# Two graph layers on 8 cores: plain fp32 for three products and for the first pair of layer 0, with loads, orders and banks laid out anew

## The chip, the cores and the metric

One Trainium2 chip, all 8 of its cores. Each core runs the same program on its own 8 of the 64 graphs. The metric is the device time of the slowest core, in microseconds. The engines of a core are called TensorE (PE; its weight loads PEld), VectorE (DVE), ScalarE (ACT), GpSimd (POOL) and SyncE (SP, which issues the DMAs).

## What is computed

64 graphs of 128 nodes and 256 features go through two layers, each followed by a residual and a layer norm:

```python
def _L0_gnn_ref(neuron_states, adjacency, Wq, Wk, Wv):
    q = jnp.einsum('bnd,ed->bne', neuron_states, Wq)
    k = jnp.einsum('bnd,ed->bne', neuron_states, Wk)
    v = jnp.einsum('bnd,ed->bne', neuron_states, Wv)
    rel = jnp.einsum('bnd,bmd->bnm', q, k)
    rel = adjacency.T[None, :, :] * rel
    rel = rel / jnp.linalg.norm(rel, axis=2, keepdims=True)
    return jnp.einsum('bnm,bmd->bnd', rel, v)

# _L1_gnn_ref: 8 heads of 32
    attn = jnp.einsum('bhnd,bhmd->bhnm', q, k) * scale
    attn = jnp.where(attn_mask[None, None] == 0, -jnp.inf, attn)
    attn = jax.nn.softmax(attn, axis=-1)
    o = jnp.einsum('bhnm,bhmd->bhnd', attn, v).transpose(0, 2, 1, 3).reshape(b, n, d)
    o = o @ w_proj + b_proj
    ln = (o - mu) * jax.lax.rsqrt(var + LN_EPS) * ln_gamma + ln_beta
    return o + ln

x = _layernorm(x + _L0_gnn_ref(x, adj, Wq, Wk, Wv), axis=-1)
x = _layernorm(x + _L1_gnn_ref(x, w_qkv, w_proj, b_proj, gamma, beta, adj), axis=-1)
```

## The kernel before

A core's 8 graphs are handled as 4 pairs; `p` is the pair and `s` the graph in it (S = 2), `c` one of C = 2 blocks of 128 features. The program has no loops on the chip: for each engine the order of all steps is written out by hand as a list of calls at the end of its function, and semaphores, numbered by pair, connect the lists. An engine works strictly down its list, so a step that waits holds up all that stands behind it. PSUM has 8 banks; a table at the head of the kernel (`u_bank`, `score_bank` and so on) says which bank each step of each pair writes, and a TensorE step names, as extra arguments, the semaphores that tell its bank is free again (`take_bank`).

Most products are made to fp32 accuracy by splitting: a tile is rounded into `hi` (ScalarE or GpSimd) and the remainder `lo` is subtracted (VectorE or GpSimd); `split_product` (L672) then runs three products hi*hi, lo*hi, hi*lo in the reduced type fp32r.

Layer 0 works with M = Wq^T Wk, made once in plain fp32 (`make_m`, L699): `m_hi`, `m_lo` are split from its banks. `project_u` makes u = M x for a pair, `split_u` stores it between the blocks of Wv in `wu_hi`/`wu_lo`, and `values_relations(p, s)` makes a graph's values and relations in one product of 384 columns. VectorE masks the relations with the adjacency (`mask_relations`, L522), ScalarE and VectorE split the relations and the values, TensorE transposes the relations, ScalarE sums their squares, GpSimd makes the norms (`relation_norm`, a power of -1/2), `layer0_out` (L746) multiplies relations and values, and VectorE adds it to x (`add_layer0`, L540), takes statistics (L548, L552) and scales (L556). For a deviation GpSimd first adds eps (L329) and then takes the power (L332).

Layer 1: `transpose_x1` (L756), split, `queries`, `keys`, `values`, then `scores(p, s)` (L797) into four banks, one for each head index r of a block. VectorE adds the mask and takes the row maxima (`maxes`, L581), ScalarE the exponentials with their sums (`exps`, L442), VectorE the inverses (L587); VectorE (L591) or GpSimd (L365) normalises; TensorE transposes (`transpose_probs`, L806), ScalarE (L449) or VectorE (L596) copies that back over `prob`; `attend` (L820) makes the attended values, ScalarE and VectorE split them into `v0_hi`, `v0_lo` (L453, L476), and `project_out` (bias at L835, then a split product) makes the projection. VectorE adds the residual (L606), centres (L614), adds the layer norm (L622) and takes statistics; the last scaling, `make_x2`, is ScalarE's (L458) for pairs 0 to 2 and VectorE's (L556) for pair 3. `prob` has two sets of tiles for four pairs.

SyncE issues the loads in the order of its list: the four halves of Wq and Wk first, `xT` of pair 0, Wv, the adjacency, and so on; gamma and beta are spread over the 128 partitions by the DMA, the row of the bias over two.

## Time and profile before

| | us |
|---|---|
| median of 3 runs (lowest and highest) | 104.28 (103.27 to 105.69) |
| profiled execution: span of its slowest core, core 5 | 101.3 |
| spans of the 8 cores in it | 96.9 to 101.3 |
| busy: TensorE, its weight loads | 77.5, 66.8 |
| busy: VectorE, ScalarE, GpSimd | 76.1, 53.4, 50.1 |

The span runs from the first to the last instruction of a core; the time of a run also has what lies around it. A row of the timeline gives start, duration and engine, the line, what is written and read, and in square brackets how long the engine had been idle before it and what ended that. Matmuls are pipelined, so the distance of starts, not the duration, is their pace.

### The profile page before, as it was taken

To read this page: it belongs to the slowest core of one execution; us is meant where nothing else is said; L and a number is where in the kernel's file an instruction comes from. 1 tells how busy PE (TensorE), PEld (TensorE's weight loads), DVE (VectorE), ACT (ScalarE), POOL (GpSimd) and SP (SyncE) were. 2 spreads that over 40 slices of the span, in tenths; PEclk is the share of its full clock that TensorE was granted. 3 is DMA by queue.
4 is the path that set the end of the run, shared out by engine and by line. 5 is a ranking of instruction groups with operands and counts; after the bars stand their busy time and mean duration, and the time that the engine had idled before them with its cause. 6 is when DMAs were issued, how large, how long until landed. Compare 5 with 4: busy or idle time off the path is not lost.

```text
span 101.3 us, 2130 instructions; the slowest of 8 cores (96.9 to 101.3 us)
## 1 busy us (share of the span) xinstructions
PE 77.5 (77%) x678; PEld 66.8 (66%) x678; DVE 76.1 (75%) x291; ACT 53.4 (53%) x201; POOL 50.1 (49%) x93
## 2 busy tenths in 40 slices
PE   5971999996199998489999963999729969969000
PEld 2531999995099997389988952778537868757000
DVE  1006236845985999599987998997999999889941
ACT  5016044500373952248595769799716999652020
POOL 3001999405980743840307004045796488955780
PEclk9998599999755999957999999999999999999985
DMA  1799995672000000000000000000001200030103
GB/s 63 107 272 327 287 242 36 51 248 108 0 0 0 3 0 3 0 6 0 3 0 0 6 0 0 3 0 6 0 0 36 69 2 6 0 104 0 52 26 132
DMA packets 3903, 5.57 MB, mean 55 GB/s; under 512 B 434, under 2 KB 2484, under 8 KB 3892
## 3 DMA queue, kind: packets, MB, share of 16 engines
q1 hardware_dynamic: 3892, 5.44, 20.5%
q8 instruction: 5, 0.08, 0.3%
q14 instruction: 6, 0.05, 0.2%
HBM read 4.39 MB, written 1.05 MB: 54 GB/s over the span
## 4 chain that ended last, share of the span: by engine, by line
PE 23%; DVE 20%; ACT 16%; DMA 13%; POOL 10%; SPq 9%; issue 6%; POOLq 1%
DMA bias_rows<-b_proj 13%; PE bank L672 13%; ACT prob L442 10%; POOL rstd L332 4%; DVE bank L581 4%; POOL prob L365 3%; PE bank L806 3%; DVE stats L548 3%; PE bank L820 2%; SPq L246 2%; PE bank L835 2%; PE bank L756 2%; DVE prob L596 2%; DVE act L540 2%; DVE act L556 2%
## 5 line engine op out<-in xcount | busy, mean ns | idle before, releaser
L442 ACT ACTIVATE prob<-bank,nmax 128x128 f32<-128x128 f32 x64 | 22.9, 400 | 2.5 <-DVE nmax L581 2.5
L365 POOL TENSOR_TENSOR prob<-prob,rinv 128x512 f32<-128x512 f32 x9 | 9.6, 1074 | 14.0 <-DVE rinv L587 14.0
L581 DVE CUSTOM_DVE_ANT_0 bank<-bank,mask_sb 128x128 f32<-128x128 f32 x64 | 16.3, 319 | 0.0
L442 ACT ACTIVATION_READ_ACCUMULATOR prob<-bank,nmax 128x1 f32 x64 | 15.3, 240 | 0.0
L332 POOL TENSOR_TENSOR rstd<-var_eps,mhalf_c 128x1 f32<-128x1 f32 (+1 forms) x20 | 12.6, 631 | 1.6
L806 PE MATMUL bank<-ident,prob 128*128 128x128 f32 x64 | 8.9, 279 | 5.0 <-POOL prob L365 4.1
L806 PEld LDWEIGHTS bank<-ident,prob 128*128 128x128 f32 x64 | 6.8, 141 | 6.6 <-ACT prob L442 3.3
L361 POOL TENSOR_TENSOR act<-act,beta 128x512 f32<-128x512 f32 x4 | 6.0, 1505 | 7.7 <-PE bank L756 7.7
L458 ACT ACTIVATE act<-act,offset,rstd 128x256 f32<-128x256 f32 x6 | 3.6, 605 | 9.8 <-POOL offset L354 9.7
L581 DVE DVE_READ_ACCUMULATOR2_ANT nmax<- 128x1 f32 x64 | 8.8, 137 | 0.0
L329 POOL TENSOR_TENSOR var_eps<-mean_var,eps_c 128x1 f32<-128x1 f32 (+1 forms) x20 | 3.8, 190 | 9.6 <-DVE mean_var L552 9.4
L406 ACT CAST v_hi<-bank 128x256 fp32r<-128x256 f32 x8 | 3.0, 376 | 9.0 <-DVE relm L522 9.0
L672 PE MATMUL bank<-xT_hi,wqk_hi 128*128 128x256 f32 x32 | 7.0, 302 | 0.0
L556 DVE TENSOR_SCALAR act<-act,mean_var,rstd 128x256 f32<-128x256 f32 x10 | 5.1, 539 | 2.4 <-POOL rstd L332 2.4
L672 PE MATMUL bank<-xT_hi,wqk_lo 128*128 128x256 f32 x32 | 6.7, 291 | 0.0
L672 PE MATMUL bank<-xT_lo,wqk_hi 128*128 128x256 f32 x32 | 6.6, 290 | 0.0
L548 DVE BATCH_NORM_STATS2 stats<-act 128x6 f32<-128x256 f32 x16 | 6.3, 413 | 0.1
L476 DVE TENSOR_TENSOR v_lo<-bank,v_hi 128x256 fp32r<-128x256 f32 (+1 forms) x12 | 5.9, 497 | 0.5 <-ACT v_hi L406 0.4
L672 PE MATMUL bank<-xT_hi,m_hi 128*128 128x256 f32 x16 | 4.0, 335 | 2.5 <-ACT m_hi L386 2.5
L281 POOL TENSOR_SCALAR xT_hi<-xT_sb 128x512 fp32r<-128x512 f32 x3 | 1.9, 628 | 8.1 <-DMA xT_sb<-xT 8.1
L476 DVE TENSOR_TENSOR xT_lo<-xT_sb,xT_hi 128x512 fp32r<-128x512 f32 x1 | 0.7, 693 | 6.8 <-ACT xT_hi L382 6.8
L476 DVE TENSOR_TENSOR wu_lo<-bank,wu_hi 128x512 fp32r<-128x512 f32 x4 | 2.8, 692 | 3.7 <-ACT wu_hi L401 3.6
(100 smaller groups left out, 238.5 us busy)
## 6 DMA issues: line engine op xcount, KB each, us to landing
xT_sb<-xT SPq DMA_DIRECT2D x4, 256.0 KB, 7.1
act<-x SPq DMA_DIRECT2D x4, 256.0 KB, 11.0
out<-act SPq DMA_DIRECT2D x8, 128.0 KB, 1.7
wqkv_sb<-w_qkv SPq DMA_DIRECT2D x1, 768.0 KB, 8.1
wq_sb<-wq SPq DMA_DIRECT2D x2, 128.0 KB, 3.1
wk_sb<-wk SPq DMA_DIRECT2D x2, 128.0 KB, 3.3
wv0T_sb<-wv0T SPq DMA_DIRECT2D x1, 256.0 KB, 5.4
beta<-beta SPq DMA_DIRECT2D x2, 128.0 KB, 13.2
```

Of the source, the lines that this page charges most:

```text
L329: nc.gpsimd.tensor_tensor(var_eps[i][p][:, graphs], mean_var[i][p][:, graphs, 1], eps_c[:, graphs], ALU.add).then_inc(var_eps_done, 1)
L332: nc.gpsimd.tensor_tensor(rstd[i][p][:, graphs], var_eps[i][p][:, graphs], mhalf_c[:, graphs], ALU.pow).then_inc(rstd_done, 1)
L361: nc.gpsimd.tensor_tensor(act[p][:], act[p][:], beta2[:], ALU.add).then_inc(x1b_done, 1)
L365: nc.gpsimd.tensor_tensor(prob[p][:, r], prob[p][:, r], rinv[p][:, r].unsqueeze(2).to_broadcast([N, J, N]), ALU.mult).then_inc(prob_done[p ...
L442: last = nc.scalar.activation(prob[p][:, r, j], bank[score_bank[p][r]][:, j * N:(j + 1) * N], ACT.Exp, bias=nmax[p][:, r, j:j + 1], scale= ...
L458: nc.scalar.activation(act[p][:, s], act[p][:, s], ACT.Identity, bias=offset[p][:, s:s + 1], scale=rstd[2][p][:, s:s + 1]).then_inc(x2_don ...
L476: return nc.vector.tensor_tensor(lo, full, hi.bitcast(fp32), ALU.subtract)
L548: nc.vector.bn_stats(stats[i][p][:, s], y).then_inc(stats_done[i][s], 1)
L556: return nc.vector.tensor_scalar(act[p][:, s], act[p][:, s], mean_var[i][p][:, s, 0:1], rstd[i][p][:, s:s + 1], ALU.subtract, ALU.mult)
L581: last = nc.vector.tensor_tensor_reduce(out=score, in0=score, in1=mask_sb[:], scale=1.0, scalar=LARGEST, op0=ALU.add, op1=ALU.min, accum_o ...
L672: last = nc.tensor.matmul(out_, l, r, start=(open_group and n == 0 and c == 0), stop=(n == 2 and c == C - 1))
L806: last = nc.tensor.transpose(bank[pT_bank[p][r]][:, j * N:(j + 1) * N], prob[p][:, r, j], ident[:])
```

## The change

M's four loads become two (Wq's and Wk's half of one block in one tile `wqk0_sb`), the layer-1 weights come in two loads (`wqk1`, `wv1w`) and gamma and beta already spread by the host (`vectors`). M is copied to SBUF in fp32 (`m_sb`) by VectorE and ScalarE, and split from there. Pair 0 of layer 0 is computed with plain fp32 products (`project_u0`, `first_values`, `first_relations`), and so are the relations' product of all pairs (`layer0_out`) and the projection (`project_out`); the splits of these operands are gone. Eps enters as a third, constant triple behind the six numbers that the statistics instruction writes, so that the aggregate's variance already holds it, and GpSimd's addition is gone. The scale of the scores moves from the weights into the maxima (`scale=-SCALE`, mask of -1e30). x1 + beta goes into a tile of its own (`x1b`), `prob` has four sets, and the lists of all engines and the bank tables are new. GpSimd normalises 15 of 16 blocks (9 before) and scales two of the last rows; VectorE copies more of q, k and v, ScalarE 14 of 16 transposed blocks (8 before).

```diff
-            for e in range(C):
-                sp.dma_start(wq0_sb[:, e], wq0[:, e]).then_inc(wqk0_loaded[e], DMA)
-                sp.dma_start(wk0_sb[:, e], wk0[:, e]).then_inc(wqk0_loaded[e], DMA)
...
+            load_wqk0(0); load_wqk0(1); load_xT(0); load_wv0T(); load_adj(); load_xT(1); load_x(0); load_xT(2)
+            load_xT(3); load_wqk1(); load_x(1); load_wv1w(); load_vectors(); load_bias(); load_wproj(); load_x(2)
...
+                nc.gpsimd.memset(stats[:, :, :, 6:8], 0.0).then_inc(pool_consts, 1)
+                nc.gpsimd.memset(stats[:, :, :, 8:9], EPS * D).then_inc(pool_consts, 1)
...
+            def o_deviation(p, s):
+                pool.wait_ge(mean_var_done[1][s], p + 1)
+                nc.gpsimd.tensor_tensor(rstd[:, 1, p, s:s + 1], mean_var[:, 1, p, s, 1:2], mhalf_c[:, 0:1],
+                                        ALU.pow).then_inc(rstd1_done[s], 1)
...
+            def take_u0():
+                dve.wait_ge(u_made, 1)
+                nc.vector.tensor_copy(flat(u0_sb[:]), bank[u_bank[0]][:]).then_inc(u0_done, 1)
...
+            def plain_product(out_, operands):
+                for c in range(C):
+                    l, r = operands(c)
+                    last = nc.tensor.matmul(out_, l, r, start=(c == 0), stop=(c == C - 1))
+                return last
...
+            def project_u0(*freed):
+                take_bank(freed)
+                pe.wait_ge(xT_loaded[0], DMA)
+                for c in range(C):
+                    pe.wait_ge(m_done[c], 1)
+                for u in range(C):
+                    last = plain_product(bank[u_bank[0]][:, u * S * N:(u + 1) * S * N], lambda c: (
+                        m_sb[:, c, u * 128:(u + 1) * 128], xT_sb[0][:, c].rearrange("p s n -> p (s n)")))
+                last.then_inc(u_made, 1)
...
                 for s in range(S):
-                    pe.wait_ge(v0_lo_done[s], p + 1)
-                    if s == 0:
-                        pe.wait_ge(relm_lo_done, p + 1)
-                    for n, (rel, v) in enumerate(((relm_hi, v0_hi), (relm_lo, v0_hi), (relm_hi, v0_lo))):
-                        last = nc.tensor.matmul(bank[o0_bank[p]][:, s * D:(s + 1) * D], rel[p][:, s], v[p][:, s],
-                                                start=(n == 0), stop=(n == 2))
+                    last = nc.tensor.matmul(bank[o0_bank[p]][:, s * D:(s + 1) * D], relm[p][:, s], v0[p][:, s],
+                                            start=True, stop=True)
                 last.then_inc(o0_made, 1)
...
-                split_product(bank[pr_bank[s][p]][:, 0:D],
-                              lambda c: (oT(v0_hi, c), wp_hi[:, c]),
-                              lambda c: (oT(v0_hi, c), wp_lo[:, c]),
-                              lambda c: (oT(v0_lo, c), wp_hi[:, c]),
-                              [(oT_lo_done, p + 1)], open_group=False).then_inc(pr_made[s], 1)
+                pe.wait_ge(oT_done[p], 1)
+                for c in range(C):
+                    last = nc.tensor.matmul(bank[pr_bank[s][p]][:, 0:D], v0[p][:, s, c * N:(c + 1) * N], wproj_sb[:, c],
+                                            start=False, stop=(c == C - 1))
+                last.then_inc(pr_made[s], 1)
```

How the lists move is shown at three places. TensorE, from the warm-up to u of pair 0, before (bank0 and bank1 hold M, then bank2 receives u):

```order
L694 MATMUL bank0<-zeros 128x512 x6
L699 MATMUL bank0<-wk0_sb,wq0_sb 128x256
L699 MATMUL bank1<-wk0_sb,wq0_sb 128x256
L699 MATMUL bank0<-wk0_sb,wq0_sb 128x256
L699 MATMUL bank1<-wk0_sb,wq0_sb 128x256
L672 MATMUL bank2<-xT_hi0,m_hi 128x256 x2
L672 MATMUL bank2<-xT_lo0,m_hi 128x256 x2
L672 MATMUL bank2<-xT_hi0,m_lo 128x256 x2
```

The same place now, and on to u of pair 1 (L693 is the plain product, L701 the split one):

```order
L725 MATMUL bank0<-wqk0_sb 128x256
L725 MATMUL bank1<-wqk0_sb 128x256
L693 MATMUL bank0<-xT_sb0,m_sb 128x256 x4
L693 MATMUL bank1<-wv0T_sb,xT_sb0 128x256 x4
L693 MATMUL bank0<-u0_sb,xT_sb0 128x128 x4
L701 MATMUL bank2<-xT_hi1,m_hi 128x256 x2
L701 MATMUL bank2<-xT_hi1,m_lo 128x256 x2
```

Twelve split products of u become four plain ones that read M and x as they are; the values and the relations of pair 0 are separate plain products. Next VectorE, from the addition of layer 0 to x of pair 0 on, before:

```order
L540 SCALAR_TENSOR_TENSOR act0<-bank1,rnorm0,act0 128x256 x2
L507 CAST bias_hi2<-bias_rows 2x256
L510 SCALAR_TENSOR_TENSOR bias_split<-bias_hi2,ident,bias_rows 2x256
L548 BN_STATS stats00<-act0 128x6 x2
L522 TENSOR_TENSOR relm2<-bank3,adj_sb 128x128
L552 BN_AGGR mean_var00<-stats00 128x2 x2
L522 TENSOR_TENSOR relm1<-bank4,adj_sb 128x128
```

VectorE now, from the first scaling of x1 of pair 0 to the two operations on the bias:

```order
L573 TENSOR_SCALAR act0<-act0,mean_var,rstd 128x256 x2
L484 TENSOR_TENSOR wu_lo0<-bank4,wu_hi0 128x2x2x128
L484 TENSOR_TENSOR wqk_lo<-wqk1_sb,wqk_hi 128x2x256
L544 TENSOR_TENSOR relm2<-bank2,adj_sb 128x128
L555 SCALAR_TENSOR_TENSOR act1<-bank1,rnorm1,act1 128x256 x2
L484 TENSOR_TENSOR xT_lo0<-bank4,xT_hi0 128x512
L518 CAST bias_hi2<-bias_rows 2x256
L524 SCALAR_TENSOR_TENSOR bias_split<-bias_hi2,ident,bias_rows 2x256
L544 TENSOR_TENSOR relm3<-bank0,adj_sb 128x128
```

The bias went from ahead of pair 0's statistics to behind the split of its transposed x1 (`xT_lo0`). Last ScalarE, around the first scaling of an output block (`act0`), before:

```order
L442 ACTIVATE prob0,rsum2<-bank2,nmax2 128x128 x4
L453 CAST v0_hi1<-bank0 128x512
L442 ACTIVATE prob0,rsum2<-bank5,nmax2 128x128 x4
L458 ACTIVATE act0<-act0,offset0,rstd20 128x256
L449 COPY prob0<-bank2 128x512
L442 ACTIVATE prob1,rsum3<-bank4,nmax3 128x128 x4
```

ScalarE now, around its last exponentials:

```order
L451 ACTIVATE prob3,rsum3<-bank2,nmax3 128x128 x4
L458 COPY prob2<-bank7 128x512
L458 COPY prob2<-bank4 128x512
L458 COPY prob2<-bank1 128x512
L451 ACTIVATE prob3,rsum3<-bank0,nmax3 128x128 x4
L467 ACTIVATE act0<-act0,offset,rstd 128x256
```

The scaling stood ahead of all exponentials of pair 3 and now stands behind them.

## Rows read from the trace of the kernel before

**Rows 1.** Timeline, VectorE and ScalarE: ends of the stages, one wait.

```profile
43.77 0.28 DVE L581 CUSTOM_DVE_ANT_0 bank<-bank,mask_sb 128x128 f32<-128x128 f32 x1
44.93 0.37 ACT L442 ACTIVATE prob<-bank,nmax 128x128 f32<-128x128 f32 x1
76.75 0.60 ACT L458 ACTIVATE act<-act,offset,rstd 128x256 f32<-128x256 f32 x1 [3.04 <-POOL offset L354]
84.33 0.49 ACT L442 ACTIVATE prob<-bank,nmax 128x128 f32<-128x128 f32 x1
98.76 0.41 DVE L556 TENSOR_SCALAR act<-act,mean_var,rstd 128x256 f32<-128x256 f32 x1 [0.44 <-POOL rstd L332]
```

**Rows 2.** Stretches: length; PE, PEld, DVE, ACT, POOL busy; granted clock, DMA.

```profile
9.77:43.77 34.00, 28.80 (x200) 27.44 (x201) 23.76 (x56) 12.43 (x38) 20.80 (x27) 0.85 0.32 77
43.77:80.30 36.53, 31.14 (x338) 27.20 (x338) 34.27 (x180) 27.82 (x123) 14.41 (x22) 0.96 0.02 6
80.30:84.67 4.37, 3.59 (x55) 3.22 (x54) 4.17 (x16) 4.37 (x26) 3.57 (x7) 1.00 0.09 30
44.93:84.67 39.74, 33.57 (x385) 29.25 (x385) 37.28 (x186) 31.70 (x148) 17.53 (x28) 0.98 0.02 8
84.67:99.17 14.50, 8.14 (x76) 6.29 (x76) 12.30 (x38) 5.64 (x12) 10.46 (x30) 0.96 0.11 38
```

**Rows 3.** Timeline, TensorE: second half of M, and the first u.

```profile
6.10 1.13 PE L699 MATMUL bank<-wk_sb,wq_sb 128*128 128x256 f32 x4 [0.22 <-DMA wk_sb<-wk]
9.77 0.55 PE L672 MATMUL bank<-xT_hi,m_hi 128*128 128x256 f32 x1 [2.54 <-ACT m_hi L386]
```

**Rows 4.** Timeline: the bias on VectorE, and a transposition behind it.

```profile
23.93 0.71 DVE L507 CAST bias_hi<-bias_rows 2x256 fp32r<-2x256 f32 x1 [2.59 <-DMA bias_rows<-b_proj]
24.67 1.45 DVE L510 SCALAR_TENSOR_TENSOR bias_split<-bias_hi,ident,bias_rows 2x256 fp32r<-2x256 f32 x1
27.36 0.48 PE L735 MATMUL bank<-ident,relm 128*128 128x128 f32 x1 [2.92 <-DVE relm L522]
```

**Rows 5.** Timeline: subtractions of two SBUF tiles on GpSimd and VectorE.

```profile
16.82 1.30 POOL L286 TENSOR_TENSOR xT_lo<-xT_sb,xT_hi 128x512 fp32r<-128x512 f32 x1
17.20 1.20 DVE L476 TENSOR_TENSOR relm_lo<-relm,relm_hi 128x256 fp32r<-128x256 f32 x1 [0.20 <-ACT relm_hi L411]
28.51 0.41 DVE L476 TENSOR_TENSOR relm_lo<-relm,relm_hi 128x256 fp32r<-128x256 f32 x1
```

**Rows 6.** Timeline, TensorE: starts of plain fp32 and of split products.

```profile
6.42 0.59 PE L699 MATMUL bank<-wk_sb,wq_sb 128*128 128x256 f32 x2
6.64 0.59 PE L699 MATMUL bank<-wk_sb,wq_sb 128*128 128x256 f32 x2
...
13.14 0.40 PE L672 MATMUL bank<-xT_lo,m_hi 128*128 128x256 f32 x2
13.38 0.40 PE L672 MATMUL bank<-xT_hi,m_hi 128*128 128x256 f32 x2
...
15.14 0.51 PE L672 MATMUL bank<-wu_hi,xT_hi 128*128 128x384 f32 x2
15.48 0.51 PE L672 MATMUL bank<-wu_hi,xT_lo 128*128 128x384 f32 x2
```

**Rows 7.** Groups by line and shape: count | busy us, mean ns | idle before.

```profile
L365 POOL TENSOR_TENSOR prob<-prob,rinv 128x512 f32<-128x512 f32 x9 | 9.6, 1074 | 14.0 <-DVE rinv L587 14.0
L591 DVE TENSOR_TENSOR prob<-prob,rinv 128x512 f32<-128x512 f32 x7 | 5.3, 770 | 0.1
L596 DVE COPY prob<-bank 128x512 f32<-128x512 f32 x8 | 5.2, 673 | 0.0
L449 ACT COPY prob<-bank 128x512 f32<-128x512 f32 x8 | 4.6, 660 | 0.0
L329 POOL TENSOR_TENSOR var_eps<-mean_var,eps_c 128x1 f32<-128x1 f32 x16 | 3.0, 189 | 3.2 <-DVE mean_var L552 3.1
L797 PE MATMUL bank<-kT,qT 32*128 32x128 f32 x128 | 5.3, 289 | 0.3 <-issue 0.2
```

More of the change, by code:

```diff
@@ L51, in sb, with sb_pairs @@
             return ctx.enter_context(nc.sbuf_tensor(name, shape, dt))
-        def sb_pairs(name, shape, dt=fp32, sets=PAIRS):
-            tiles = [sb(f"{name}{b}", shape, dt) for b in range(sets)]
-            return [tiles[p % sets] for p in range(PAIRS)]
+        def sb_pairs(name, shape, dt=fp32):
+            return [sb(f"{name}{p}", shape, dt) for p in range(PAIRS)]
         def sem(name):
@@ new lines, in make_m @@
+            def make_m(e):
+                pe.wait_ge(wqk0_loaded[e], DMA)
+                for a in range(C):
+                    last = nc.tensor.matmul(bank[m_bank[a]][:, 0:D], wqk0_sb[:, e, 0, a * 128:(a + 1) * 128],
+                                            wqk0_sb[:, e, 1], start=(e == 0), stop=(e == C - 1))
+                    if e == C - 1:
+                        last.then_inc(m_made, 1)
+            def project_u0(*freed):
[7 more added lines that the diff above has]
+                last.then_inc(u_made, 1)
```

798 lines of the change are left out of this document (408 added, 390 removed).

## The prediction

> **What bounds the kernel now.** I read the page first: no engine is full over the span; TensorE and VectorE lead, ScalarE and GpSimd are busy about half of it. So the time is made by stages with different limits, and I cut the span where the work changes: layer 0 up to the first row maximum of the softmax (43.77 us), the softmax from the first to the last exponential (44.93 to 84.67), and the tail up to the last VectorE instruction (99.17) [rows 1]. The table by stretches gives each stage's load [rows 2].
>
> In the first stage TensorE is busy 28.80 of 34.00 us, at a mean granted clock of 0.85 [rows 2]: with levels of 1 and 0.5 that is some 10 us of 34 at 1.2 GHz. Two idle spells stand before such stretches: 2.54 us until M's rounded copy is there (9.77), and 2.92 us until a relation matrix is masked (27.36) [rows 3, 4]. The second has a cause far away: VectorE waits 2.59 us for the row of the bias, then spends 0.71 and 1.45 us on it, and everything of layer 0 is queued behind [rows 4].
>
> In the softmax stage VectorE is the full engine: 34.27 of 36.53 us up to its last maximum at 80.30. ScalarE has 31.70 us of work in 39.74 and waits 8.0 [rows 2]; 3.04 of these stand before the first scaling of an output row block, with exponentials queued behind it [rows 1]. In the tail VectorE is busy 12.30 of 14.50 [rows 2].
>
> **The change, part by part.**
>
> *Start.* M's product still ends at 7.23 (6.10 + 1.13) [rows 3]. Its four loads become two, in the same place at the head; TensorE waited only 0.22 us for the last of them [rows 3], so I take no gain. Now M is copied in fp32 by two engines at once (about 0.4 us, like the VectorE operation of 128x256 at 28.51 [rows 5], and a hand-over: 7.8) and pair 0's u is computed from it without any split; before, u began at 9.77. I count 2.0 us and a shorter idle spell (about 0.6 us, estimated from the copy, in place of 2.54).
>
> *What a plain product costs.* M's own product is plain fp32: one product of 256 columns is two instructions, and the starts at 6.42 and 6.64 are 0.22 us apart, so 0.44 us. A split product is three instructions, each 0.12 us apart (two from 13.14 to 13.38), so 0.36 us; with 384 columns one takes 0.175 us (15.14 to 15.48) [rows 6]. So plain fp32 saves TensorE nothing: 0.08 us more per product, 8 products for the relations (+0.6) and 16 for the projection (+1.3). What it saves is the splitting on the other engines.
>
> *First stage after.* TensorE's list from u of pair 0 to the scores of pair 0, at full clock: u and v of pair 0, 8 products (3.5); its relations, 4 of 128 columns, taken at half price (0.9); u of pairs 1 to 3, 36 instructions (4.3); values and relations of pairs 1 to 3, 36 of 384 columns (6.3); relations' products of pairs 0 to 2 (2.6); transposes (14 at about 0.12: 1.7); queries and keys (24: 2.9); scores (1.3, a quarter of their group [rows 7]). Together 23.5. From 7.8 that is 31.3 if nothing waits. In the same stretch TensorE now idles 5.2 us [rows 2]. After, the bias no longer stands in VectorE's way (its two operations come after the split of x1 of pair 0, with 2.2 us at the most, behind which only queries wait), so I take 3 us of waits, bounds 0 and 5.2. Scores at 34.3, first maximum at 34.8, against 43.77: 9.0 us earlier.
>
> *Softmax after.* VectorE gives away six normalisations (0.770 each), six copies of transposed probabilities (0.673) and four subtractions of the attended values; it gains five bank copies and one [rows 7]: 4.6 + 4.0 + 2.7 less 4.0, so about 7.3 us less from the first maximum to the end. Its pair-0 work of layer 1 is also put behind most maxima. So VectorE no longer sets the pace; ScalarE does. Between its first and last exponential it had 18 other instructions; now 16 (five more copies of probabilities; two q and k, two v, one attended value and two scalings fewer), so 31.70 less two at 0.6, 30.5. Its waits: the scalings now stand behind the last exponential, so the 3.04 goes, and with VectorE less loaded I take 4 of the 8.0, bounds 0 and 8.0. Stage: 1.2 from first maximum to first exponential as now, then 34.5 instead of 39.74.
>
> GpSimd takes the six normalisations at 1.074 instead of 0.770 [rows 7]: 0.3 us of latency each, 1.8 if all lay on the path; I count them as part of the 4 us of waits. The Trainium skill (GPSIMD Engine Reference, 4.1 Engine selection) says to keep elementwise work of two inputs on VectorE, GpSimd being about twice as slow; by that the six would cost 4.6 us of latency, where the rows give 1.4 times and 1.8 us.
>
> *Tail after.* Constants in the statistics take away the addition of eps, 0.19 us each [rows 7], on the path about three times: 0.5 less. Two subtractions of attended values go: 1.3 less. The plain projection of pairs 2 and 3 adds 0.6. Layer 1 of pairs 0 and 1 now lies almost wholly behind the last maximum on VectorE, where before pair 0's was done by then: up to 4 us of work, of which I let 2 reach the end (VectorE had 2.2 us free in the tail). 14.50 becomes 15.3; bounds 13 and 17.
>
> *Elsewhere at nothing.* Loads of x, of layer 1's weights and of the vectors: the last things needed in layer 0 are needed at 25 us or later, and now even the bias, issued near the end, had landed by 23.9 [rows 4]; if that cover were gone, the start of pairs 2 and 3 would move by as much. Splits of w_proj and pair 0 that vanish were beside TensorE's work.
>
> **Sum**, against the profiled span of 101.3: 34.8 + 1.2 + 34.5 + 15.3 = 85.8, and 2.1 from the last VectorE instruction to the end (99.17 to 101.3 [rows 1]), 87.9. The median of the runs, 104.28, lies 3.0 above that span, so the forecast is 91.0. A second way agrees: VectorE had 50.7 us of work from first maximum to end (34.27, 4.17 and 12.30 [rows 2]); 43.4 after, with its present 4.7 us of waits from 34.8 gives 82.9, below the 85.8, so ScalarE's path decides.
>
> **Rivals.** (a) The waits stay: the new order only moves them, ScalarE waits 8.0 and TensorE 5.2 as today. For it: each of the two stages has a chain through all four engines, and less work does not shorten a chain. Against it: the two largest waits have single causes that the new order removes. 91.0 + 4.0 + 2.2 = 97.2.
>
> (b) GpSimd and VectorE block each other. At 17.20 a subtraction of two SBUF tiles took 1.20 us, against 0.41 at 28.51, while a GpSimd subtraction ran to 18.12 [rows 5]. After, GpSimd normalises 15 times instead of 9, and VectorE still has the eight additions of layer 1 and one normalisation of this kind after the first maximum: 9 x 0.8 = 7.2 us if each meets one, on an engine that is full in the tail. 98.2. Against it: the later additions stand after the last normalisation. The Trainium skill (SBUF — State Buffer, Who interferes with whom) says that a VectorE instruction with two SBUF inputs and a GpSimd instruction that reads SBUF exclude each other; the trace agrees, 1.20 against 0.41.
>
> (c) Slower: TensorE runs layer 0 at 1.2 GHz. The list of 23.5 us would take 47.0, and the time would be 114.5. It decides at 13.3 us, the distance to today: from 57% of the list at half clock on. For it: some 10 us of this stage are at half clock now. Against it: those stretches follow idle spells of 2.54 and 2.92 us, and after M I see none as long.
>
> (d) The change doesn't do what it says: plain fp32 frees the other engines, but the work freed was beside TensorE, and only the removal of the two stalls counts. Then layer 0 still shortens, which is (a).
>
> (e) Better: ScalarE almost never waits; 91.0 - 4.0, with TensorE at 1 us of waits: 85.
>
> **How the numbers follow.** Forecast (88 to 95) 0.57; (a) with (d) 0.20; (b) 0.09; (c) 0.03; (e) 0.11. The likeliest gives 91.0. With 0.18 outside (half of (e), (c), and what of (a) and (b) comes together), the range is 87.0 to 97.5. A measurement of this kernel tells about 2% from no change, 102.2 us. Only (a) and (b) together with part of (c) reach it: faster 0.92, same 0.05, slower 0.03.
>
> **What would show it.** Right: u of pair 0 starts by 8.2, the granted clock of layer 0 near 1, first maximum at 32 to 37, last exponential ends at 67 to 74, no VectorE wait for the bias; ScalarE the fullest engine between the exponentials. Wrong: a first maximum after 40 (then TensorE's waits or clock), ScalarE waits of 8 or more (a), layer-1 additions of 1 us (b), or a tail over 18 us, where I would have sent too much of VectorE's work to the end.

## The result and the profile after

The changed kernel runs in 86.83 us (median of 4, 85.47 to 87.81), the kernel before in 104.98 beside it: ratio 0.827, 95% interval 0.809 to 0.845. The forecast was 91.0 with a range of 87.0 to 97.5: the direction held, and the time lies just under the range. The ratios below leave out disturbed executions (the cores of one die held to a lower clock, or a time over 1.5% above the fastest), and the medians hold them all.

The head of the page, the granted clock by slices, and the chain of waits, of the slowest core (5, as before) in an execution of 86.60 us:

```profile
span 84.5 us, 2026 instructions; the slowest of 8 cores (82.7 to 84.5 us)
...
PE 73.8 (87%) x654; PEld 61.8 (73%) x654; DVE 65.3 (77%) x273; ACT 51.1 (61%) x196; POOL 44.3 (52%) x73
...
PEclk9999999999999999999999999999999999999955
...
PE 58%; DVE 12%; DMA 12%; issue 6%; SPq 3%; ACT 3%; POOL 1%; POOLq 1%; DVEq 0%
```

VectorE has 65.3 us of work instead of 76.1, and TensorE is at full clock up to the tail. The table by stretches (columns as in [rows 2]): first u to first maximum, first to last exponential, the rest:

```profile
9.00:35.20 26.20, 24.93 (x184) 22.47 (x184) 20.26 (x51) 12.35 (x38) 9.03 (x13) 1.00 0.31 100
36.31:66.68 30.37, 30.37 (x342) 27.09 (x341) 28.97 (x168) 30.10 (x144) 20.59 (x23) 1.00 0.01 2
66.68:82.35 15.67, 10.83 (x111) 8.01 (x109) 14.22 (x46) 6.22 (x14) 12.55 (x28) 0.93 0.15 51
```

Against [rows 2]: the first stretch is 7.8 us shorter, at a clock of 1.00 instead of 0.85, with GpSimd at 9.03 instead of 20.80 us. The middle one, the softmax stage, is 30.37 instead of 39.74 us, and in it ScalarE works 30.10 and waits 0.27 where it waited 8.0. The tail is 1.2 us longer. From the timeline, M and the first u, the bias, and the ends of the stages:

```profile
4.50 3.78 PE L725 MATMUL bank<-wqk_sb 128*128 128x256 f32 x8 [0.58 <-DMA wqk_sb<-wqk]
9.00 1.97 PE L693 MATMUL bank<-xT_sb,m_sb 128*128 128x256 f32 x8 [0.72 <-DVE m_sb L491]
...
27.83 0.27 DVE L518 CAST bias_hi<-bias_rows 2x256 fp32r<-2x256 f32 x1
28.14 0.47 DVE L524 SCALAR_TENSOR_TENSOR bias_split<-bias_hi,ident,bias_rows 2x256 fp32r<-2x256 f32 x1
...
35.20 0.28 DVE L607 CUSTOM_DVE_ANT_0 bank<-bank,mask_sb 128x128 f32<-128x128 f32 x1
```

They answer [rows 3], [rows 4] and the first of [rows 1]: the bias is waited for no longer and takes 0.7 us instead of 2.2, the first maximum comes at 35.20 instead of 43.77. M ends later on this core, at 8.28 instead of 7.23.

So the time splits into 35.20 to the first maximum, 1.11 to the first exponential, 30.37, 15.67, 2.15 to the end of the span, and 2.1 around it: 86.6. The forecast had 34.8, 1.2, 34.5, 15.3, 2.1 and 3.0. One term is far off, the softmax stage by 4.1 us, and one by 0.9, what lies around the span.

### The profile page after: what moved, and what is told of

Its sections match the earlier page's. It is cut to its first block, busy times and chain, and to the rows that moved or that the text cites. A ratio compares the mean times of both kernels' runs of the same rounds, so it can differ in the third digit from the quotient of the medians.

```text
span 84.5 us, 2026 instructions; the slowest of 8 cores (82.7 to 84.5 us)
## 1 busy us (share of the span) xinstructions
PE 73.8 (87%) x654; PEld 61.8 (73%) x654; DVE 65.3 (77%) x273; ACT 51.1 (61%) x196; POOL 44.3 (52%) x73
## 4 chain that ended last, share of the span: by engine, by line
PE 58%; DVE 12%; DMA 12%; issue 6%; SPq 3%; ACT 3%; POOL 1%; POOLq 1%; DVEq 0%
PE bank L701 25%; DMA xT_sb<-xT 12%; PE bank L890 9%; PE bank L861 9%; PE bank L875 5%; PE bank L853 4%; DVE act L573 3%; PE bank L887 3%; PE bank L802 2%; DVE stats L563 2%; PE bank L813 1%; DVE act L555 1%; SPq L239 1%; DVE v L641 1%; DVE act L649 1%
## 5 line engine op out<-in xcount | busy, mean ns | idle before, releaser
L358 POOL TENSOR_TENSOR prob<-prob,rinv 128x512 f32<-128x512 f32 x15 | 15.7, 1061 | 3.4 <-DVE rinv L614 3.3
L327 POOL TENSOR_TENSOR rstd<-mean_var,mhalf_c 128x2 f32<-128x2 f32 x4 | 2.8, 694 | 12.4 <-DVE mean_var L569 12.4
L890 PE MATMUL bank<-wproj_sb,v 128*128 128x256 f32 x32 | 9.0, 405 | 0.0
L458 ACT COPY prob<-bank 128x512 f32<-128x512 f32 x14 | 8.2, 683 | 1.3 <-PE bank L861 1.2
L322 POOL TENSOR_TENSOR rnorm<-ssq,mhalf_c 128x2 f32<-128x2 f32 x4 | 2.9, 719 | 9.4 <-ACT bank L428 9.4
L701 PE MATMUL bank<-xT_hi,wqk_hi 128*128 128x256 f32 x32 | 6.9, 299 | 0.0
L890 PEld LDWEIGHTS bank<-wproj_sb,v 128*128 128x128 f32 x32 | 5.4, 189 | 1.4
L701 PE MATMUL bank<-xT_hi,wqk_lo 128*128 128x256 f32 x32 | 6.4, 282 | 0.0
L701 PE MATMUL bank<-xT_lo,wqk_hi 128*128 128x256 f32 x32 | 6.4, 283 | 0.0
L353 POOL TENSOR_TENSOR x1b<-act,vectors_sb 128x512 f32<-128x512 f32 x4 | 5.6, 1411 | 0.0
L701 PEld LDWEIGHTS bank<-xT_hi,wqk_hi 128*128 128x128 f32 x32 | 5.0, 190 | 0.6 <-DVE xT_lo L484 0.4
L331 POOL TENSOR_TENSOR rstd<-mean_var,mhalf_c 128x1 f32<-128x1 f32 x8 | 4.4, 550 | 1.9 <-DVE mean_var L569 1.9
L701 PEld LDWEIGHTS bank<-xT_lo,wqk_hi 128*128 128x128 f32 x32 | 5.0, 191 | 0.0
```

The costliest lines, as they stand in the source:

```text
L331: nc.gpsimd.tensor_tensor(rstd[:, 1, p, s:s + 1], mean_var[:, 1, p, s, 1:2], mhalf_c[:, 0:1], ALU.pow).then_inc(rstd1_done[s], 1)
L353: nc.gpsimd.tensor_tensor(x1b[p][:], act[p][:], vectors_sb[:, 1].unsqueeze(1).to_broadcast([N, S, D]), ALU.add).then_inc(x1b_done, 1)
L358: nc.gpsimd.tensor_tensor(prob[p][:, r], prob[p][:, r], rinv[p][:, r].unsqueeze(2).to_broadcast([N, J, N]), ALU.mult).then_inc(softmax_ste ...
L458: nc.scalar.copy(flat3(prob[p][:, r]), bank[pT_bank[p][r]][:]).then_inc(softmax_step[p][r], 1)
L701: last = nc.tensor.matmul(out_, l, r, start=(n == 0 and c == 0), stop=(n == 2 and c == C - 1))
L890: last = nc.tensor.matmul(bank[pr_bank[s][p]][:, 0:D], v0[p][:, s, c * N:(c + 1) * N], wproj_sb[:, c], start=False, stop=(c == C - 1))
```

## Experiments

**Theory.** ScalarE's 8.0 us of waits hung on a full VectorE (34.27 of 36.53 us [rows 2]). The change took the load away, so the waits went almost to nothing, not to half. **Rivals:** the four sets of probabilities did it; the scalings moved behind the exponentials did it. The trace before does not decide it: 3.04 of the 8.0 us stand before the first scaling [rows 1], 2.54 before exponentials that lack their maxima, 1.35 before a copy of keys and 1.11 before attended values:

```profile
49.19 0.59 ACT L430 COPY kT<-bank 128x512 f32<-128x512 f32 x1 [1.35 <-PE bank L672]
...
56.29 0.37 ACT L442 ACTIVATE prob<-bank,nmax 128x128 f32<-128x128 f32 x1 [1.77 <-DVE nmax L581]
...
59.04 0.37 ACT L442 ACTIVATE prob<-bank,nmax 128x128 f32<-128x128 f32 x1 [0.77 <-DVE nmax L581]
```

Open beside this: which engine bounds that stage now, whether M can end earlier, whether GpSimd and VectorE still hold each other up, and what the bias had cost. The stage is taken below from the start of the first exponential to the start of the last, 30.02 us in the changed kernel.

### What made ScalarE wait

Six normalisations go back to VectorE, each behind its inverses:

```diff
-            inverses(0, 2); mean_variance(0, 3, 1); ...
+            inverses(0, 2); normalise(0, 2); mean_variance(0, 3, 1); ...
```

(and so for (0,0), (0,1), (0,3), (1,1) and (1,3)).

> Six normalisations (all of pair 0, two of pair 1) go from GpSimd back to VectorE, each right behind its inverses, at 0.77 us each: 4.6 us more on an engine that is busy 28.97 of the 30.37 us between first and last exponential. Theory: the 8.0 us that ScalarE waited in the kernel before came of a full VectorE, whose maxima were late; then ScalarE's waits in this stage come back, from 0.3 to 3 or more, and the time is 2.5 to 4.5 us more. Rival: it was the new order and the four sets of probabilities that took the waits away; the shorter way (0.77 for 1.07 us and no handing over) makes up for the load, VectorE's layer-0 work of pair 3 moves back a little, and it is 0 to 1 us more.

Measured 91.65 us, ratio 0.876 (0.870 to 0.881) against 0.821 (0.816 to 0.826) for the changed kernel unedited. The stage, and ScalarE's two longest waits in it:

```profile
35.84:71.00 35.16, 30.44 (x340) 26.85 (x339) 34.46 (x173) 30.31 (x142) 13.89 (x16) 1.00 0.01 2
...
44.17 0.37 ACT L451 ACTIVATE prob<-bank,nmax 128x128 f32<-128x128 f32 x1 [1.28 <-DVE nmax L607]
...
61.15 0.37 ACT L451 ACTIVATE prob<-bank,nmax 128x128 f32<-128x128 f32 x1 [1.65 <-DVE nmax L607]
```

The stage is 5.1 us longer, and the time grew by about 5.7 us (from the two ratios), more than the 2.5 to 4.5 expected. VectorE is full again (34.46 of 35.16), ScalarE's work is nearly unchanged (30.31) and it waits 4.85 us, 4.1 of them for maxima. VectorE's work grew by 5.7 us, more than six times 0.77, because some of its operations met GpSimd's: one normalisation took 1.57 us where the others took 0.69, and two scalings 1.69 where they had taken 0.81. So about 1.8 us of the 5.7 is such meetings and the rest the load itself.

```profile
56.46 1.57 DVE L618 TENSOR_TENSOR prob<-prob,rinv 128x512 f32<-128x512 f32 x1
```

With four sets and late scalings in place the waits are back, so neither rival keeps them away by itself. Whether the light VectorE would do it without them was not run. The rivals alone, in the kernel before:

```diff
-        prob = sb_pairs("prob", [N, R, J, N], sets=2)
+        prob = sb_pairs("prob", [N, R, J, N])
...
-                if p >= 2:
-                    scalar.wait_ge(oT_made, p - 1)
```

> The kernel before with four sets of probabilities instead of two, so that no exponential of pairs 2 and 3 waits for attended values. If the two sets made ScalarE wait in the kernel before: 1 us less or more. If VectorE's fullness did (34.27 of 36.53 us): within 0.5 us of the kernel before.

104.73 us beside 104.60, ratio 1.004 (1.000 to 1.009): nothing. And the scalings:

```diff
-            ... exps(2, 1); make_x2(0, 0); take_pT(2, 0)
-            exps(3, 0); make_x2(0, 1); take_pT(2, 3); ... exps(3, 3); take_v1(3)
+            ... exps(2, 1); take_pT(2, 0)
+            exps(3, 0); take_pT(2, 3); ... exps(3, 3); make_x2(0, 0); make_x2(0, 1); take_v1(3)
```

> The kernel before with ScalarE's two scalings of pair 0's output moved from ahead of the last exponentials to behind them; at the first of the two ScalarE stood for 3.04 us. If that wait set the last exponential (84.3): it ends 2 to 3 us earlier and the time is 1.5 to 3 us less. If VectorE, whose last maximum ends at 80.3, sets the pace: ScalarE waits at another place, the last exponential moves by less than 1.2 us and the time by less than 1.

104.68, ratio 0.995 (0.986 to 1.005). ScalarE's timeline (core 0) shows where the 3.04 us of [rows 1] went:

```profile
73.66 0.59 ACT L449 COPY prob<-bank 128x512 f32<-128x512 f32 x1 [2.19 <-PE bank L806]
```

The next instruction in ScalarE's list waits 2.19 us instead, for transposed probabilities. The last exponential comes 1.15 us sooner after the first (38.25 us on this core, 39.40 in [rows 1], both at a granted clock of 0.97), but the last VectorE instruction does not: 54.05 us after the first exponential, 54.24 before. The prediction had counted the removal of the 3.04 as a reason for fewer waits; alone it is worth nothing that can be measured.

### Which engine bounds the softmax stage now

The records show TensorE busy in all 30.02 us and ScalarE in 29.75, and the chain of waits runs through TensorE alone there:

```profile
by line: PE bank L701 41.2%; PE bank L861 19.5%; PE bank L890 14.0%; PE bank L853 10.9%; PE bank L875 6.7%; PE bank L887 4.1%; PE bank L802 2.8%; PE bank L813 1.4%
```

Less work on TensorE (without the low passes of layer 1's values):

```diff
-                    last = split_product(bank[v1_bank[p]][:, s * D:(s + 1) * D],
-                                         lambda c: (xT_hi[p][:, c, s], wv1_hi[:, c]),
-                                         lambda c: (xT_hi[p][:, c, s], wv1_lo[:, c]),
-                                         lambda c: (xT_lo[p][:, c, s], wv1_hi[:, c]))
+                    last = plain_product(bank[v1_bank[p]][:, s * D:(s + 1) * D],
+                                         lambda c: (xT_hi[p][:, c, s], wv1_hi[:, c]))
```

> The changed kernel without the two low passes of layer 1's values (one pass of three; 8 TensorE instructions less per pair, 24 of them between the first and the last exponential: 2.9 us at 0.12 each). In the trace after, TensorE and ScalarE are both full there (30.37 and 30.10 of 30.37 us). TensorE alone the bound: that stage is 2.5 to 2.9 us shorter. Both the bound: ScalarE, with 30.1 us of work, holds it; 0.2 to 1.2 us shorter in this stage, and some 0.5 more before the first exponential where a pair's values lie there. ScalarE alone: nothing in this stage.

84.72 us, ratio 0.812 (0.806 to 0.817). Its stage, and below it the stage of the changed kernel unedited:

```profile
34.58:64.78 30.20, 28.36 (x316) 24.13 (x315) 29.65 (x167) 29.81 (x143) 20.59 (x22) 1.00 0.01 2
```

```profile
36.31:66.33 30.02, 30.02 (x339) 26.81 (x338) 28.76 (x167) 29.75 (x142) 20.32 (x22) 1.00 0.01 2
```

TensorE's busy time falls by 1.7 us and the stage does not get shorter (30.20). The 0.6 us won lie in the tail, where pair 3's values stand (16.02 us from the last exponential's start to the end of the last VectorE instruction before, 15.22 now). The run also holds a new meeting with GpSimd, a normalisation of 1.62 us on VectorE instead of 0.69, which may hide part of the gain. Then less work on ScalarE, which copies back half of each block and leaves the other half untransposed:

```diff
-                nc.scalar.copy(flat3(prob[p][:, r]), bank[pT_bank[p][r]][:]).then_inc(softmax_step[p][r], 1)
+                nc.scalar.copy(flat3(prob[p][:, r])[:, 0:256], bank[pT_bank[p][r]][:, 0:256]).then_inc(softmax_step[p][r], 1)
```

> The changed kernel in which ScalarE copies back only the first half of each transposed block of probabilities (14 copies of 256 columns instead of 512, about 0.27 us less each, 10 or 11 of them between the first and last exponential: 2.8 us of ScalarE; the other half of the block keeps untransposed values). ScalarE alone the bound: the stage is 2.3 to 2.8 us shorter. Both: TensorE holds it, 0 to 0.6 us shorter. TensorE alone: 0 to 0.3.

Ratio 0.820 (0.814 to 0.825), the same as the changed kernel. The stage on core 4, and the copies in it by shape:

```profile
34.56:63.93 29.37, 29.37 (x336) 26.24 (x335) 28.00 (x165) 28.30 (x142) 20.05 (x20) 1.00 0.01 3
...
L458 ACT COPY prob<-bank 128x256 f32<-128x256 f32 x10 | 3.6, 395 | 0.9 <-PE bank L861 0.8
```

ScalarE has 1.45 us less to do; the stage is 0.65 us shorter, and the copies wait 0.9 us, most of it for TensorE's transposes. But the time is the same, because the tail is longer by as much. From the first exponential to the end of the last VectorE instruction, in the changed kernel, with ScalarE's edit and with TensorE's:

```profile
36.31:82.35 46.04, 41.20 (x451) 35.09 (x449) 43.18 (x213) 36.33 (x155) 33.14 (x50) 0.97 0.06 19
...
34.56:80.60 46.04, 41.19 (x451) 35.07 (x449) 43.06 (x213) 34.02 (x155) 33.45 (x50) 1.00 0.06 19
...
34.58:80.00 45.42, 38.68 (x419) 31.31 (x417) 43.58 (x213) 36.28 (x155) 33.63 (x50) 1.00 0.06 19
```

Both edits together:

> Both of the two: without the low passes of layer 1's values on TensorE, and only half of each transposed block copied on ScalarE. If TensorE and ScalarE bound the softmax stage together, this alone gives more than the sum of the two single edits: 2 to 3 us less, until VectorE (28.97 of 30.37 us) is full. If one engine bounds it alone, it gives what the better of the two single edits gives.

84.92 us, ratio 0.812 (0.808 to 0.816), and this stage:

```profile
34.86:64.30 29.44, 27.52 (x312) 23.49 (x311) 28.89 (x165) 28.17 (x142) 19.95 (x20) 1.00 0.01 2
```

The stage is no shorter than with ScalarE's edit alone, and the stretch to the last VectorE instruction, 45.41 us, no shorter than with TensorE's alone. So ScalarE's list sets when the last exponential comes, by 0.65 us at the most, as forecast. It does not set the end: that moved with TensorE's work and not with ScalarE's, as the chain has it, and other engines stand 0.62 us behind TensorE. Which of them comes next was not settled; VectorE has 28.89 of the 29.44 us. The last run of this group moves one copy from ScalarE to VectorE, in the faster version of the next section:

```diff
-            ... take_pT(1, 2); take_pT(1, 1); take_pT(1, 3);
+            ... take_pT(1, 2); take_pT(1, 3);
...
-            ... inverses(2, 2); take_pT(1, 0)
+            ... inverses(2, 2); take_pT(1, 0); take_pT(1, 1)
```

> The changed kernel with both meetings of VectorE and GpSimd taken apart (as in the earlier run that did this alone) and one copy of transposed probabilities (pair 1, index 1) moved from ScalarE (0.73 us) to VectorE (0.67). ScalarE is busy 29.8 of 30.0 us between first and last exponential there, TensorE as the trace models it all of it, VectorE 28.75. If ScalarE sets that stage and the next engine stands 0.6 us behind, as the run with half copies showed: the stage is 0.2 to 0.6 us shorter. Rival: VectorE, with 29.4 us then, delays a maximum or an inverse by as much: 0 to 0.5 us longer.

84.62 us, ratio 0.813 (0.804 to 0.821): nothing gained on 0.810. Its stage is 0.5 us longer than the 30.08 of that version, as the rival had it: ScalarE waits 0.9 us although VectorE has less to do than it (28.91 and 29.65):

```profile
33.48:64.06 30.58, 30.30 (x339) 26.84 (x339) 28.91 (x168) 29.65 (x143) 22.59 (x24) 1.00 0.01 3
```

### GpSimd and VectorE

Two slow pairs are left before the first maximum. VectorE and GpSimd in the changed kernel:

```profile
24.26 1.28 POOL L283 TENSOR_TENSOR wqk_lo<-wqk_sb,wqk_hi 128x512 fp32r<-128x512 f32 x1
24.42 1.67 DVE L484 TENSOR_TENSOR wqk_lo<-wqk_sb,wqk_hi 128x512 fp32r<-128x512 f32 x1
...
32.93 1.27 POOL L353 TENSOR_TENSOR x1b<-act,vectors_sb 128x512 f32<-128x512 f32 x1
33.01 1.66 DVE L573 TENSOR_SCALAR act<-act,mean_var,rstd 128x256 f32<-128x256 f32 x2 [0.47 <-POOL rstd L327]
```

```diff
-            ... mean_variance(0, 0, 0); mask_relations(2, 1); make_x1(0, 0)
-            make_x1(0, 1); split_u(3); split_wqk(0); mask_relations(2, 0); ...
+            ... mean_variance(0, 0, 0); split_wqk(0); mask_relations(2, 1)
+            make_x1(0, 0); make_x1(0, 1); split_u(3); mask_relations(2, 0); ...
...
-            ... x1_deviation(2); add_beta(0); relation_norm(3)
-            split_wv1(); x1_deviation(3); ...
+            ... x1_deviation(2); relation_norm(3)
+            split_wv1(); add_beta(0); x1_deviation(3); ...
```

> Two steps are moved by a few places so that a VectorE and a GpSimd operation with SBUF inputs no longer meet: the split of layer 1's weights on VectorE (1.67 us at 24.4 in the trace after) goes ahead of a mask and the scalings, and GpSimd's addition of beta for pair 0 (1.27 at 32.9, beside which two scalings of x1 on VectorE take 1.66 each) goes behind the other weight split. If the two meetings lie on the way to the first maximum: the slow ones take 0.4 to 0.5 again, and the first maximum comes 0.5 to 1.9 us earlier than 35.2. Rival: TensorE's list is what sets the first maximum (1.3 us of waits in all are left from u of pair 0 to it), so at most 0.3 us is won, or the later addition of beta and weight split meet something else and it is the same.

83.99 us, ratio 0.810 (0.804 to 0.815), against 85.31 and 0.821 (0.816 to 0.826) for the unedited kernel beside it: 1.3 us, the fastest version of this study. The same operations there:

```profile
21.97 0.69 DVE L484 TENSOR_TENSOR wqk_lo<-wqk_sb,wqk_hi 128x512 fp32r<-128x512 f32 x1 [0.52 <-ACT wqk_hi L380]
...
31.42 0.73 DVE L573 TENSOR_SCALAR act<-act,mean_var,rstd 128x256 f32<-128x256 f32 x2 [0.15 <-POOL rstd L327]
```

0.69 for 1.67 and 0.73 for 1.66 us: 1.9 us of VectorE, and the first maximum falls from 34.1 to 32.0 as a mean over the eight cores, while the softmax stage keeps its length (30.08). Of these 2.1 us 0.5 is u's earlier start in that execution (7.5 for 8.0), which the edit does not touch; from u to the first maximum it is 1.6. The Trainium skill (SBUF — State Buffer, Who interferes with whom) says that a scaling of this kind, with one SBUF input, can also take the ports that VectorE shares with GpSimd, and that whoever comes second waits for the whole instruction; the trace agrees, 1.66 us beside the addition and 0.73 apart from it.

### M and its loads

The unedited kernel is the base of these runs:

> The changed kernel itself, unedited, as the base of the other three: 86 to 87.5 us, span 84 to 85, M's product ends near 8.3 us, first maximum near 35.2, last exponential ends near 66.7.

85.31 us, a little under the 86 to 87.5 expected. Over the cores of the two profiles M ended between 5.9 and 8.4 us. Two more warm-up products (`WARM_UP = 8` for 6):

> Two more warm-up products, so that TensorE has no idle spell before M. In the trace after, M's 8 instructions start 0.43 us apart (in the kernel before the second half went at 0.22) behind an idle spell of 0.58 us. Theory: the idle spell is what puts M at the half clock; then M's starts stand 0.22 to 0.3 apart, M ends by 7.4 instead of 8.3, and since TensorE is full from there to 62 us nearly all of it reaches the end: 0.7 to 1.0 us less. Rival: the load sets M's start and the clock is not yet up at that time whatever runs before it; then M ends at 8.3 to 8.8 and the time is 0 to 0.5 us more.

85.53 us, ratio 0.825 (0.821 to 0.828): no gain. M on core 4:

```profile
1.58 3.19 PE L719 MATMUL bank<-zeros 128*128 128x512 bf16 x7
4.56 3.20 PE L725 MATMUL bank<-wqk_sb 128*128 128x256 f32 x8
```

No idle spell stands before M, and it still takes 3.05 to 3.20 us on three of the cores, and 1.9 to 2.3 on the other five. As a mean over the cores it takes 2.5 us instead of 3.0, but starts later (4.6 for 4.1) and ends at the same 7.0 to 7.2. So the idle spell is at most a part of what makes M slow. The granted clock is 1.00 while M runs, on the slow cores as on the others; the cause stays open. Four loads again:

```diff
-                sp.dma_start(wqk0_sb[:, e], wqk0[e]).then_inc(wqk0_loaded[e], DMA)
+                for h in range(2):
+                    sp.dma_start(wqk0_sb[:, e, h], wqk0[e][:, h]).then_inc(wqk0_loaded[e], DMA)
```

> Wq's and Wk's halves are loaded by four DMAs again as in the kernel before, into the same tile. Theory: the doubled load lands later than two single ones, so the first half of M begins 0.3 to 0.7 us earlier (near 3.9 instead of 4.50), and with no idle spell before it M ends at 7.2 to 7.6: 0.7 to 1.0 us less in all. Rival: the loads land together whatever their number, or the second half then waits for its own pair; M ends within 0.2 us of 8.3 and the time does not move.

Ratio 0.832 (0.823 to 0.841): no gain either.

```profile
3.71 1.91 PE L726 MATMUL bank<-wqk_sb 128*128 128x256 f32 x4
6.96 1.13 PE L726 MATMUL bank<-wqk_sb 128*128 128x256 f32 x4 [1.34 <-DMA wqk_sb<-wqk]
```

The first half starts 0.8 us earlier than at 4.50, and the second waits 1.34 us for its own pair. M ends at 7.4 as a mean over the cores, 7.2 with two loads: their number does not matter here. Warm-up in the faster version:

> The faster version so far (both meetings of VectorE and GpSimd taken apart, 83.99 us) with two more warm-up products. In the run with eight warm-up products alone u of pair 0 began on the latest core at 8.5 us, with six at 9.1, but on the earliest at 7.1 with either. If the latest core's M sets the time: 0.2 to 0.6 us less than 83.99. If M's later start on the early cores counts as much: the same within 0.3.

84.16 us, ratio 0.814 (0.811 to 0.817): the same as without it.

### What the bias had cost

The bias moved alone, in the kernel before:

```diff
-            mask_relations(1, 0); split_v0(1, 0); split_u(2); add_layer0(0); split_bias()
+            mask_relations(1, 0); split_v0(1, 0); split_u(2); add_layer0(0)
...
-            ... split_wqk(); split_x1T(0); split_relations(2); ...
+            ... split_wqk(); split_x1T(0); split_bias(); split_relations(2); ...
```

> The kernel before with one step moved: the two VectorE operations on the bias go from behind the addition of layer 0 to x of pair 0 to behind the split of pair 0's transposed x1. There VectorE waited 2.59 us for the load and spent 0.71 and 1.45 on it, 4.7 us in all, and TensorE stood 2.92 us for a masked relation behind it, with its clock at half after that. Theory: this one stall and the half-clock stretch behind it are the larger part of the 8.6 us by which the first maximum came earlier; then the first maximum comes 3.5 to 6 us earlier than 43.8 and the time is 3.5 to 6 us less. Rival: other waits (bank copies, splits of relations and values) stand right behind; 0.5 to 2.5 us less.

104.48 us beside 104.60, ratio 1.008 (1.004 to 1.012): no gain at all, where theory and rival gave 0.5 us and more. Core 5, GpSimd, VectorE and TensorE:

```profile
24.04 0.62 POOL L281 TENSOR_SCALAR wp_hi<-wproj_sb 128x512 fp32r<-128x512 f32 x1 [4.42 <-DMA wproj_sb<-w_proj]
24.75 1.29 POOL L286 TENSOR_TENSOR wp_lo<-wproj_sb,wp_hi 128x512 fp32r<-128x512 f32 x1
26.00 0.80 POOL L281 TENSOR_SCALAR wv_hi<-wqkv_sb 128x512 fp32r<-128x512 f32 x1
26.88 1.26 POOL L286 TENSOR_TENSOR wv_lo<-wqkv_sb,wv_hi 128x512 fp32r<-128x512 f32 x1
...
28.38 0.72 POOL L332 TENSOR_TENSOR rstd<-var_eps,mhalf_c 128x2 f32<-128x2 f32 x1
...
29.13 1.13 DVE L556 TENSOR_SCALAR act<-act,mean_var,rstd 128x256 f32<-128x256 f32 x2 [2.81 <-POOL rstd L332]
...
30.40 0.63 PE L756 MATMUL bank<-ident,act 128*128 128x128 f32 x4 [3.23 <-DVE act L556]
```

A second wait had stood beside the first: GpSimd waits 4.42 us for the projection's weights, splits them and the values' weights, and only then makes the deviation of pair 0. VectorE, rid of the bias, waits for that, and TensorE idles 3.23 us instead of 2.92. GpSimd's step alone, then both:

```diff
-            ... relation_norm(0); split_wproj(); split_wv1()
-            x1_deviation(0); scale_wq(); relation_norm(1); add_beta(0); ...
+            ... relation_norm(0); x1_deviation(0); split_wv1()
+            scale_wq(); relation_norm(1); split_wproj(); add_beta(0); ...
```

> The kernel before with one step of GpSimd's list moved: the split of the projection's weights goes from ahead of the deviation of pair 0's first norm to behind the norm of the relations of pair 1, and the deviation goes ahead of the split of the values' weights. There GpSimd waited 4.79 us for the load of these weights and spent 0.62 and 1.26 us on them. The bias stays where it was on VectorE (2.59 us of waiting, 2.16 of work), so pair 0's statistics are late anyway. Theory (two waits stand side by side, each covers the other): 0 to 1 us less. Rival (GpSimd's wait alone holds pair 0): 2.5 to 5 us less.

> The kernel before with both steps moved, the two operations on the bias on VectorE and the split of the projection's weights on GpSimd. Moving the bias alone gave nothing: VectorE then stood 2.8 to 4.1 us for the deviation of pair 0. Theory: with both out of the way pair 0's x1 is made 2.5 to 4 us earlier, TensorE has no idle spell of 3 us and no half clock behind it; the first maximum comes 2 to 5 us earlier (38.5 to 41.5) and the time is 2 to 5 us less. Rival: the softmax stage, where VectorE is full, is reached through a third wait (pairs 1 to 3 on VectorE and ScalarE), and less than 1.5 us is won.

Alone: ratio 1.002 (0.996 to 1.007). Both: 102.55 us, 0.988 (0.982 to 0.994). Each wait covered the other, and the two together are worth 1.2 us, as the rival had it; the theory gave 2 to 5. The spells of 3 us are gone: between 20 and 36 us no wait of TensorE or VectorE is longer than 0.66 us on any core. The first maximum comes at 41.57 instead of 42.05 us (means over the cores), a rough mean, as single cores of this execution lie between 40.79 and 42.42. The common root, the spread loads:

```diff
-            sp.dma_start(gamma_bc[:], on_rows(gamma, 128)).then_inc(vectors_loaded, DMA)
-            for s in range(S):
-                sp.dma_start(beta2[:, s], on_rows(beta, 128)).then_inc(vectors_loaded, DMA)
...
             load_x(3)
+            sp.dma_start(gamma_bc[:], on_rows(gamma, 128)).then_inc(vectors_loaded, DMA)
+            for s in range(S):
+                sp.dma_start(beta2[:, s], on_rows(beta, 128)).then_inc(vectors_loaded, DMA)
```

> The kernel before with only its loads in another order: the three loads of gamma and beta that the DMA spreads over 128 partitions go behind all others. In the trace before, the DMA rate falls from 240 to 330 GB/s to 36 and 51 about 15 to 20 us, and the projection's weights and the bias, issued behind, land at 23.9. Theory: the spread loads cause that gap, and it is the common root of both waits; the weights and the bias land by 19, both waits shrink to under 0.5 us with no list changed, and the time falls by 2 to 5 us, as with both steps moved. Rival: the gap comes from elsewhere, or beta is then late for its addition (33 us): within 1 us of the kernel before, or slower.

101.90 us beside 104.07, without a ratio; its six times, 99.77 to 102.75, lie under all 17 of the kernel before, 102.77 to 106.03. The DMA rate in 40 slices of the span, before (core 5) and in this run (core 3):

```profile
GB/s 63 107 272 327 287 242 36 51 248 108 0 0 0 3 0 3 0 6 0 3 0 0 6 0 0 3 0 6 0 0 36 69 2 6 0 104 0 52 26 132
```

```profile
GB/s 50 181 236 259 309 355 313 62 39 17 0 0 3 0 3 0 7 0 0 3 0 7 0 0 3 0 7 0 0 0 58 61 0 0 52 56 30 24 58 108
```

The gap (36 and 51) moves to the end of the loads (62, 39, 17), so it belongs to the spread loads. GpSimd rounds the projection's weights at 19.05 (core 3) instead of 23.88 without waiting, and the first maximum comes at 39.4 us (mean). In the changed kernel the same loads put back:

```diff
-                sp.dma_start(vectors_sb[:], vectors).then_inc(vectors_loaded, DMA)
+                for v in (0, 1, 2):
+                    sp.dma_start(vectors_sb[:, v], vectors[min(v, 1):min(v, 1) + 1].to_broadcast([128, D])
+                                 ).then_inc(vectors_loaded, DMA)
```

> The changed kernel with gamma and beta spread by the DMA again, in three loads at the place of the one load of already spread vectors. If the loads were the common root but the new lists no longer need the late ones early (the bias at 27.8 us, x of pairs 2 and 3 near 29 and later, no split of the projection's weights): the bias lands 3 to 5 us later, near 24, and the time moves by less than 0.7 us. Rival: x of pair 2 is late for its addition: 1 to 3 us more.

85.49 us, ratio 0.823 (0.817 to 0.829): as without them. Under the new lists nothing early needs what lands late. Last, lists and loads together in the kernel before:

> The kernel before with both list steps moved (bias, split of the projection's weights) and the spread loads behind all others. Mean over the eight cores of the first maximum so far: kernel before 42.05, both steps moved 41.57, loads last 39.40, changed kernel 34.07. If waits and late loads made most of the 8.0 us: 36 to 38 and 4 to 6 us less. If they made a third, and the rest is the work itself (splits of pair 0, of relations and values, of M): 38.5 to 39.5, no better than the loads alone, 1.5 to 3 us less than the kernel before.

102.90 us, ratio 0.996 (0.991 to 1.000), first maximum at 40.96 (mean): no better than the loads alone, and outside both 36 to 38 and 38.5 to 39.5. Why is not known. Its earliest core, 5, from the first u to the first maximum:

```profile
9.38:39.29 29.91, 25.51 (x200) 23.96 (x201) 23.37 (x56) 12.46 (x38) 22.11 (x27) 0.99 0.38 90
```

At a clock of 0.99 and with both waits and the gap out of the way this stretch still takes 29.9 us, with 23.37 us on VectorE and 22.11 on GpSimd; in the changed kernel it takes 26.2 with 20.26 and 9.03. So late loads and the two waits make 2.7 of the 8.0 us by which the first maximum came earlier (42.05 to 34.07, means), as far as these runs show, and 1.8 is u's earlier start (9.8 to 8.0). That the rest comes with the splitting that left GpSimd and VectorE and with the new order is an argument: no run parts those two.

## Why the prediction missed

- **M still ends at 7.23, u starts by 8.2.** Missed on the slowest core (8.28 and 9.00), met on the mean of the eight (7.17 and 8.04). The 7.23 lay near the mean of its eight cores (7.21), but M's end spreads over 2.3 us from core to core in the changed kernel, and the time is that of the slowest of eight.
- **First stage, 23.5 us of list and 3 of waits, first maximum at 34.8.** The sum came out (35.20), by luck: u started 1.2 us later than counted and the list took 1.4 more (24.93), and the waits 1.7 less (1.27). Its reason did not hold. The bias was no cause by itself (ratio 1.008 without it), and "splits of w_proj ... that vanish were beside TensorE's work" was wrong: that split, with its load, was the twin of the bias. Removing both was worth 1.2 us, so the stalls alone, as in rival (d), do not make this stage's gain. The fp32 pace of [rows 6] was near: 1.97 us for the eight instructions of u, 0.25 each for 0.22.
- **Loads at nothing.** Wrong for the old lists (the spread loads alone cost about 2 us there), right for the new ones (0.823 with them, 0.821 without).
- **ScalarE's work 30.5.** Right, 30.10. **Its waits 4 of 8.0.** This is the step that failed: they were 0.27, and with them the stage was 30.4 instead of 34.5. I halved them as a guess. The sums at hand pointed lower: 37.28 us of VectorE's work in the stage [rows 2] less the 7.3 counted is 30.0, under ScalarE's 30.5, and my second way, too, had VectorE's path as the shorter one. The run with six normalisations put back showed the reverse: VectorE full, 4.85 us of waits. This was rival (e), with 0.11 and 85 us.
- **ScalarE's path decides.** True of the last exponential alone, by 0.65 us. The end followed TensorE's list, which the prediction did not add up for this stage: 1.45 us less on ScalarE left the stretch to the last VectorE instruction at 46.04 us, less on TensorE made it 45.42. That the two lists are nearly as long (30.02 and 29.75) is why the 30.5 fits; that is luck.
- **Tail 15.3.** 15.67.
- **GpSimd normalises at 1.4 times VectorE's time.** 1061 ns after; GpSimd has 1% of the chain of waits, and taking six of them back cost 5.1 us of the stage. Of rival (b) a part came true, 1.9 us, not where I looked (seven of layer 1's eight additions took 0.44 to 0.48 us, one 0.87) but in layer 0.
- **Around the span 3.0.** 2.1. The 3.0 was the median of the runs less the span of one fast execution, so it held their spread as well; that execution itself had 2.0 (103.27 and 101.3).

## What to carry to other kernels

When an engine is full and others wait for it, do not halve their waits as a guess: add up what every engine has left in the stage, TensorE's too, and take the longest list. In this kernel the waits then went to 0.27 us; where the lists lie within a microsecond, as in the run with one copy moved, some come back. Do not take the last step of one engine for the end: two runs brought the last exponential forward by 0.65 and 1.15 us without a gain in time. Before costing a stall, ask what else was waiting at the same time behind another load; here two waits side by side covered each other, and removing one showed nothing. With eight cores a start that depends on a DMA landing is a distribution, and the forecast should use the late end of it.
